# Two attentions over the batch elements in another form: one with tokens on the partitions, one in a single stretch of 260 columns with float32 products replaced by high and low parts

## What was changed

The shared function is replaced by two. The relative attention (`l3_attn`) now runs once over all 260 columns. Its input and its projection weights are split into a high and a low part in fp32r, and each projection is three fp32r matmuls. Of the 128 products of q and k, those of odd t are split too, the high part on ScalarE and the low part on GpSimd, and are added up by two fp32r matmuls over all 128 rows, with a shifted view of a padded `hsel`; those of even t stay float32. The projections of v follow the scores, under the softmax, which is made in two halves. The spreading matmul contracts 32 rows instead of 128 and writes four banks in turn; in every other group VectorE adds two of the four weighted values. The causal attention (`token_attention`) puts 128 tokens on the partitions, in eight tiles. Scores are sums along the free axis on VectorE, only the ten causal pairs are made, and TensorE adds and transposes the weighted values with the identity; VectorE works on the scores of a tile between steps of the softmax of the tile before. Its two weights are fetched during the layer norm ahead.

```diff
-def short_attention(chip, tag, by_pos, first, COL, chunks, nblk, scale, causal, relative, finish):
-
+def l3_attn(chip, tag):
...
+    C, NB, HD = AFTER_L2, 8, 64
+    QRING, RING, PRING, HRING, SUMS, DELAY = 3, 12, 10, 4, 3, 7
+    PARTS = 2
...
+    score_items = [(o, a, t) for o in range(NB) for a in range(POS) for t in range(POS)]
+    units = [(a, o, t) for a in range(POS) for o in range(NB) for t in range(POS)]
+    NS, NU = len(score_items), len(units)
+    NG = NU // POS
+    on_vector = lambda g: g % 2 == 1
...
+            def project(n):
+                i, o, t = items[n]
+                need(pe, kept, n - POS + 1 if n < NQK else n - 1)
+                pe.wait_ge(w_low_in, o + 1 if n < NQK else NB + 1)
+                out = pj[bank(n)][:, :]
+                for step, (wa, xa) in enumerate(((w_high, x_high), (w_high, x_low), (w_low, x_high))):
+                    mm = nc.tensor.matmul(out, wa[:, i, o, :], xa[:, t, :], start=step == 0, stop=step == 2)
+                mm.then_inc(proj_ps, 1)
+
+            def score(n):
+                o, a, t = score_items[n]
+                pe.wait_ge(prod_in, n + 1)
+                if t % 2:
+                    m = n // 2
+                    rows = hsel_r[:, o, 96 - 32 * a:96 - 32 * a + P]
+                    pe.wait_ge(prod_high_in, m + 1)
+                    nc.tensor.matmul(S[:, t, :], rows, prod_high[:, m % HRING, :], start=(o, a) == (0, 0), stop=False)
+                    pe.wait_ge(prod_low_in, m + 1)
+                    nc.tensor.matmul(S[:, t, :], rows, prod_low[:, m % HRING, :], start=False,
+                                     stop=(o, a) == (NB - 1, POS - 1)).then_inc(score_ps, 1)
+                else:
+                    nc.tensor.matmul(S[32 * a:32 * a + 32, t, :], hsel[:, o, :], prod[:, n % PRING, :],
+                                     start=o == 0, stop=o == NB - 1).then_inc(score_ps, 1)
+
+            def spread(n):
+                a, o, t = units[n]
+                need(pe, pv_in, n - POS + 1)
+                rows = slice(32 * a, 32 * a + 32)
+                nc.tensor.matmul(S[:, n % POS, :], psel[rows, o, :], parts[rows, t, :], start=True, stop=True).then_inc(bc_ps, 1)
...
+            for m in range(NS // 2):
+                pool.wait_ge(prod_high_in, m + 1)
+                need(pool, score_ps, 2 * (m - HRING) + 2)
+                nc.gpsimd.tensor_tensor(prod_low[:, m % HRING, :], prod[:, (2 * m + 1) % PRING, :], prod_high[:, m % HRING, :].bitcast(F32),
+                                        ALU.subtract).then_inc(prod_low_in, 1)
...
+            def high_part(m):
+                act.wait_ge(prod_in, 2 * m + 2)
+                need(act, score_ps, 2 * (m - HRING) + 2)
+                nc.scalar.activation(prod_high[:, m % HRING, :], prod[:, (2 * m + 1) % PRING, :], ACT.Copy).then_inc(prod_high_in, 1)
...
+            for n, (o, a, t) in enumerate(score_items):
+                dve.wait_ge(kept, per_block * o + 2 * max(a, t) + 2)
+                need(dve, score_ps, n - PRING + 1)
+                nc.vector.scalar_tensor_tensor(prod[:, n % PRING, :], k[:, o % QRING, t, :], rel(k_rel, a, t), q[:, o % QRING, a, :],
+                                               ALU.add, ALU.mult).then_inc(prod_in, 1)
...
+            def pair(g):
+                first = POS * g + 2
+                dve.wait_ge(pv_in, first + 2)
+                here = pv[:, first % RING, :]
+                nc.vector.tensor_tensor(here, here, pv[:, (first + 1) % RING, :], ALU.add).then_inc(pair_in, 1)
...
+                if n >= RING:
+                    dve.wait_ge(sum_in, n_sums[(n - RING) // POS + 1])
+                nc.vector.scalar_tensor_tensor(pv[:, n % RING, :], v[:, o, t, :], rel(v_rel, a, t), S[:, n % POS, :],
+                                               ALU.add, ALU.mult).then_inc(pv_in, 1)
+                if t == 1 and n >= POS and on_vector(n // POS - 1):
+                    pair(n // POS - 1)
...
+def token_attention(chip, tag, x, xn, h1, qkv_w, wo_w, fetched, n_fetched, scale):
 
     nc = chip.nc
+    HD, N, RING = P // N_HEAD, SEQ // P, 3
+    first_pair = [sum(POS - u for u in range(t)) for t in range(POS)]
+    PAIRS = sum(POS - t for t in range(POS))
+    pairs = lambda t: slice(first_pair[t], first_pair[t] + POS - t)
+    by_head = lambda a: a.rearrange("p s (h d) -> p s h d", d=HD)
+    cols = lambda n: slice(n * P, (n + 1) * P)
...
+            def project(n):
+                for t in range(POS):
+                    need(pe, qkv_in, POS * (n - 1) + t + 1)
+                    nc.tensor.matmul(pj[t][:, :], xn[:, t, cols(n)], qkv_w[:, :, 0, :], start=True, stop=True).then_inc(proj_ps, 1)
+
+            def gather(n):
+                pe.wait_ge(pv_in, POS * (n + 1))
+                need(pe, ov_in, n - 1)
+                for s in range(POS):
+                    for t in range(s + 1):
+                        mm = nc.tensor.matmul(o_ps[n % 2][:, s, :], pv[:, n % 2, first_pair[t] + s - t, :], chip.ident[:, :],
+                                              start=t == 0, stop=t == s)
...
+            def products(n):
+                dve.wait_ge(qkv_in, POS * (n + 1))
+                need(dve, score_in, POS * (n - 1))
+                for t in range(POS):
+                    kt = qkv[:, n % RING, t, 1, :].unsqueeze(1).broadcast_to([P, POS - t, P])
+                    nc.vector.tensor_tensor(prod[:, n % 2, pairs(t), :], qkv[:, n % RING, t:POS, 0, :], kt, ALU.mult).then_inc(prod_in, 1)
+
+            def scores(n):
+                dve.wait_ge(filled, 1)
+                need(dve, less_in, n - 1)
+                for t in range(POS):
+                    dve.wait_ge(prod_in, POS * n + t + 1)
+                    nc.vector.tensor_reduce(sc[:, n % 2, t:POS, t, :], by_head(prod[:, n % 2, pairs(t), :]), AX.X, ALU.add).then_inc(score_in, 1)
...
+            def weigh(n):
+                dve.wait_ge(p_in, n + 1)
+                need(dve, ov_ps, n - 1)
+                for t in range(POS):
+                    p = e[:, n % 2, t:POS, t, :].unsqueeze(3).broadcast_to([P, POS - t, N_HEAD, HD])
+                    vt = by_head(qkv[:, n % RING, t:t + 1, 2, :]).broadcast_to([P, POS - t, N_HEAD, HD])
+                    nc.vector.tensor_tensor(by_head(pv[:, n % 2, pairs(t), :]), p, vt, ALU.mult).then_inc(pv_in, 1)
...
+            for n in range(N + 3):
+                if n < N:
+                    products(n)
+                if 1 <= n < N + 1:
...
-                sp.wait_ge(l_in, 16 * len(copies))
+                for t, d in copies[2:]:
+                    sp.dma_start(t[:], d).then_inc(fetched, 16)
+                sp.wait_ge(l_in, 16 * 2)
...
-
-        short_attention(chip, tag, xn[:, :].rearrange("p (s c) -> p s c", s=POS), 0, COL, SEQ // COL, 1, 8 ** -0.5, True, False, finish)
+        by_pos = lambda a: a[:, :].rearrange("p (s c) -> p s c", s=POS)
+        token_attention(chip, tag, by_pos(chip.x), by_pos(xn), by_pos(h1), w[f"{tag}_qkv_w"], w[f"{tag}_wo_w"], fetched, 16 * 2, 8 ** -0.5)
```

More of the change, by code:

```diff
@@ L1255 @@
 N_HEAD = 16
-def short_attention(chip, tag, by_pos, first, COL, chunks, nblk, scale, causal, relative, finish):
+def l3_attn(chip, tag):
     nc = chip.nc
[L1262 to L1279, removed]
-    with ExitStack() as ctx:
[L1282 to L1305, removed]
-        block = ctx.enter_context(nc.Block())
@@ L1308, in _ @@
         @block.sync
         def _(sp):
[L1310 to L1313, removed]
+            for o in range(0, NB, 2):
+                sp.dma_start(qkv_w[:, 0:2, o:o + 2, :], chip.dram[f"{tag}_qkv_w"][:, 0:2, o:o + 2, :]).then_inc(qk_in[o // 2], 16)
+                if o == 0:
+                    for n in ("qkv_b", "hsel", "k_rel"):
+                        sp.dma_start(w[f"{tag}_{n}"][:], chip.dram[f"{tag}_{n}"]).then_inc(fixed_in, 16)
@@ L1315, in _ @@
+            sp.dma_start(qkv_w[:, 2, :, :], chip.dram[f"{tag}_qkv_w"][:, 2, :, :]).then_inc(v_w_in, 16)
+            for n in ("psel", "low", "v_rel", "wo_w", "out_b"):
+                sp.dma_start(w[f"{tag}_{n}"][:], chip.dram[f"{tag}_{n}"]).then_inc(late_in, 16)
         @block.tensor
         def _(pe):
[L1317 to L1362, removed]
@@ new lines, in spread, with out @@
+            def spread(n):
[3 more added lines that the diff above has]
+                nc.tensor.matmul(S[:, n % POS, :], psel[rows, o, :], parts[rows, t, :], start=True, stop=True).then_inc(bc_ps, 1)
+            def out(g):
+                a, o, _ = units[POS * g]
+                if o == 0:
+                    need(pe, out_in, a - 1)
+                pe.wait_ge(sum_in, n_sums[g + 1])
+                nc.tensor.matmul(pj[2 + a % 2][:, :], wo_w[:, o, :], pv_sum[:, g % SUMS, :], start=o == 0, stop=o == NB - 1).then_inc(wo_ps, 1)
@@ new lines, in _ @@
+            pe.wait_ge(x_low_in, 1)
+            pe.wait_ge(fixed_in, 16 * 3)
+            pe.wait_ge(hsel_in, 2)
+            per_block = NQK // NB
+            for n in range(per_block):
+                project(n)
```

(112 more changed lines are left out.)

277 lines of the change are left out of this document (177 added, 100 removed).

## The computation

```python
# in the layer "L1_ffn": heads of 8 channels, 4 groups that share k and v, causal over the 4 positions
qkv = jnp.einsum('sbh,oh->sbo', ln1, qkv_weight)
...
scores = jnp.einsum('bgqsd,bgtd->bgqst', qb, kb) * scale
causal = jnp.tril(jnp.ones((S, S), bool))
scores = jnp.where(causal, scores, jnp.finfo(scores.dtype).min)
attn = jax.nn.softmax(scores, axis=-1)
ao = jnp.einsum('bgqst,bgtd->bgqsd', attn, vb)
...
proj = jnp.einsum('sbh,oh->sbo', ao, proj_weight)
h1 = hidden_states + proj

# the layer "L3_attn": 16 heads of 64 channels, not causal, with embeddings of the distance in k and in v
qkv = inputs @ W_in.T + b_in
...
k_dist = k_dist_emb[dist]
v_dist = v_dist_emb[dist]
attn = jnp.einsum('bhsd,bhtd->bhst', q, k) + jnp.einsum('bhsd,std->bhst', q, k_dist)
attn = jax.nn.softmax(attn, axis=-1)
out = jnp.einsum('bhst,bhtd->bhsd', attn, v) + jnp.einsum('bhst,std->bhsd', attn, v_dist)
out = out.transpose(2, 0, 1, 3).reshape(slen, bsz, h * d)
return out @ W_out.T + b_out
```

## The kernel as it stood

| what | value |
| --- | --- |
| time, median of 3 runs | 4549.47 us (4534.43 to 4678.33) |
| the profiled execution | 4584.2 us, span 4582.4 us, cores from 4521.7 to 4582.4 us |
| granted TensorE clock of the cores, mean | 0.805 to 0.844 |
| busy in the span | PE 79%, PEld 46%, DVE 66%, ACT 50%, POOL 50% |
| causal attention (L1_ffn) | wait for weights 10.1 us, first q.k product at 1495.5 us, last weighted value at 1626.9 us |
| relative attention (L3_attn) | wait for weights 17.7 us, first projection at 3927.5 us, last sum of weighted values at 4191.3 us |

### Its profile

The page is one execution under the profiler, slowest core; times in us unless marked ns, Lnnn a source line. Parts: engine busy times, 40 slices in busy tenths (PEclk is TensorE's granted clock), DMA queues, the critical chain, the costliest instruction groups (busy, mean ns, idle before and its releaser), DMA issues. The chain is left out here.

```text
span 4582.4 us, 82077 instructions; the slowest of 8 cores (4521.7 to 4582.4 us)
## 1 busy us (share of the span) xinstructions
PE 3597.6 (79%) x29828; PEld 2117.8 (46%) x29828; DVE 3018.2 (66%) x4629; ACT 2270.7 (50%) x4434; POOL 2291.2 (50%) x2071
## 2 busy tenths in 40 slices
PE   5677787786887549946588888888989898796977
PEld 2122223331222226614366666666767676354655
DVE  5999972458997665456477767666676764456543
ACT  3644443136554117621266666666666665211655
POOL 0699960006993107704276666565666563034633
PEclk8688897796767769968799998998878777765877
DMA  1232210002331000022132232222323121100000
GB/s 43 43 74 69 71 40 24 10 2 68 101 97 35 2 21 1 1 102 65 52 116 73 73 96 75 86 90 74 104 74 100 61 76 48 38 1 25 1 21 3
DMA packets 107905, 246.80 MB, mean 54 GB/s; under 512 B 20311, under 2 KB 37407, under 8 KB 105330
## 3 DMA queue, kind: packets, MB, share of 16 engines
q1 hardware_dynamic: 106546, 238.41, 17.0%
q0 software_dynamic: 960, 3.15, 0.2%
HBM read 190.11 MB, written 51.39 MB: 53 GB/s over the span
## 5 line engine op out<-in xcount | busy, mean ns | idle before, releaser
L3306 POOL TENSOR_TENSOR L_ffn_t<-L_ffn_t 128x512 f32<-128x512 f32 x328 | 420.5, 1282 | 580.2 <-DVE L_ffn_t L3363 579.9
L497 PE MATMUL L_attn_Y<-L_attn_hC,ident 128*128 128x512 f32 x768 | 506.9, 765 | 38.9 <-POOL L_attn_hC L575 32.8
L3361 DVE TENSOR_TENSOR L_ffn_t<-L_ffn_A,L_ffn_tabs_in 128x512 f32<-128x512 f32 x328 | 224.8, 685 | 266.1 <-issue 198.4
L517 ACT ACTIVATE L_attn_dA<-L_attn_dt,L_attn_A 128x512 f32<-128x512 f32 x384 | 257.0, 688 | 224.1 <-DVE L_attn_h L656 220.3
L3317 POOL TENSOR_TENSOR L_ffn_t<-L_ffn_t,L_ffn_rn 128x512 f32<-128x512 f32 x328 | 352.5, 1075 | 24.6 <-POOL L_ffn_rn L3312 0.4
L568 POOL TENSOR_TENSOR L_attn_dBx<-L_attn_dtx,L_attn_Bs 128x512 f32<-128x512 f32 x256 | 318.1, 1267 | 6.2 <-DVE L_attn_h L656 6.0
L3161 ACT ACTIVATE L_ffn_sq<-L_ffn_A 128x512 f32<-128x512 f32 x328 | 195.9, 597 | 243.2 <-PE L_ffn_A L2997 241.5
L3015 PE MATMUL L_ffn_T<-ident,L_ffn_t 128*128 128x128 f32 x1312 | 234.1, 309 | 91.1 <-ACT L_ffn_oT L3210 60.7
L2997 PE MATMUL L_ffn_A<-L_ffn_w_high,L_ffn_h_high 128*128 128x512 f32 x496 | 261.3, 527 | 45.2 <-DVE L_ffn_w_low L3404 29.9
L486 PE MATMUL L_attn_Cb<-L_attn_parts,L_attn_pick 64*128 64x512 f32 x256 | 153.4, 599 | 166.8 <-DVE L_attn_hC L666 130.9
L3015 PEld LDWEIGHTS L_ffn_T<-ident,L_ffn_t 128*128 128x128 f32 x1312 | 179.0, 157 | 169.6 <-issue 78.2
(11 more groups left out here) (458 smaller groups left out, 9381.4 us busy)
## 6 DMA issues: line engine op xcount, KB each, us to landing
L_ffn_vs<-L_ffn_vd SPq DMA_DIRECT2D x552, 128.0 KB
L_attn_Bs<-L_attn_Brows SPq DMA_DIRECT2D x128, 512.0 KB, 4.4
L_ffn_vd<-L_ffn_vn SPq DMA_DIRECT2D x64, 512.0 KB, 2.6
L_ffn_wqkv_in<-in_L_ffn_wqkv SPq DMA_DIRECT2D x6, 1536.0 KB, 7.9
L_ffn_tabs_in<-in_L_ffn_tabs SPq DMA_DIRECT2D x8, 512.0 KB, 7.1
L_ffn_wo_in<-in_L_ffn_wo SPq DMA_DIRECT2D x6, 512.0 KB, 9.3
L_ffn_vd<-L_ffn_vn SPq DMA_DIRECT2D x8, 384.0 KB, 3.0
L_ffn_w_in<-in_L_ffn_w SPq DMA_DIRECT2D x6, 384.0 KB, 3.3
```

The source lines that it names most:

```text
L497: nc.tensor.matmul(Y[o][:, half(s)], chip.ident[:, :], hC[:, k % HC, :], start=state(s) == 0, stop=state(s) == NS - 1).then_inc(Y_ps, 1)
L517: nc.scalar.activation(dA[k % DA][:, :], dt[:, o, span(s)], ACT.Exp, scale=A[:, o, state(s):state(s) + 1]).then_inc(dA_in, 1)
L3306: nc.gpsimd.tensor_tensor(now, now, t2[:, g % 2, :, :, :], ALU.add).then_inc(sum_in, 1)
L3361: nc.vector.tensor_tensor(t1[:, g % GRING, :, :, :], x, table(0), ALU.mult).then_inc(t1_in, 1)
```

## Measured

Run time went down by 3.0%.

The changed kernel takes 4405.38 us (median of 5 runs, 4387.76 to 4454.66), the kernel before 4554.96 us (5 runs). The ratio is 0.9696, with a 95% interval of 0.961 to 0.978: 3.0% faster. Some executions of every kernel run in a slower state, in which the cores of one die show a lower granted clock, so each ratio here is of the faster runs alone and need not be that of the medians. The profiled execution has a span of 4403.5 us against 4582.4 us. Part of that difference is the clock elsewhere: on core 6, whose mean granted clock was the same in both traces (0.844 and 0.846), the span fell from 4521.7 to 4389.1 us, by 132.6 us.

The account below looks back on a forecast made before the run. TensorE was taken to bound the relative attention's scores and VectorE the causal attention. The relative part's 193 us against 284 (91 less) and the causal part's 118 against about 148 (30 less) gave 4428 us, range 4385 to 4480.

Parts of the forecast that it names:

- The total and its split: Whole kernel: 30 us less from the causal attention and 91 from the relative one, together 121 us, so 4428 us.
- VectorE's price in the causal attention: Causal attention: VectorE is the limit, 1115 ns per two-SBUF-operand tensor_tensor of 512 columns; 13 us a tile, eight tiles 105.
- The pace of the relative attention's scores: Relative attention's score part: TensorE busy without a gap; projections 35 us, odd products 23, even 38, some 95, taken as 88.
- What a split product saves: Relative attention's score part: 64 odd products of two fp32r matmuls take 23 us, 64 even ones of 0.6 us take 38.
- Spreading: Relative attention: formerly a TensorE-VectorE round trip at clock 0.50; now VectorE takes 67 us, TensorE's output projections add some: 74.
- 91 us: Relative attention's forecast saving: its parts sum to 193 us in the new form against 284 before.
- The way to the other side: Relative attention: odd scores' way over ScalarE and GpSimd stalls TensorE, clock drops to 0.50, whole gain lost, 4560 us.

## Afterwards

### Why the prediction was right, and where its sums were not

**What caused the gain.** The kernel went from 4554.96 to 4405.38 us (ratio 0.9696, 0.961 to 0.978) because both attentions became shorter, each by its own means. With the causal attention alone in its new form the kernel took 0.983 of the time before (0.975 to 0.991), with the relative one alone 0.9816 (0.977 to 0.986). On a core whose mean clock was the same in both traces, the causal stretch, layer norm to layer norm, shrank by 70.4 us and the relative one by 61.7, of a span that fell by 132.6. In the causal stretch VectorE, which sets the pace there, has 30 us less to do (76.5 us instead of 106.5) and stands idle for 40 us less: it works on the scores of the next tile between the steps of the softmax, where in each of the four chunks before TensorE waited 13 us for the softmax. In the relative one 27 us came from the spreading of the weights, which four PSUM banks in place of two explain: with two banks again the weighted values took 102.9 us instead of 72.5. Another 26.5 us came between the first projection and the first weighted value. Splitting the products into high and low parts gives little of it, as with all products float32 again the whole stretch grew by only 3 to 4 us; what the fp32r projections and the single stretch of 260 columns each give there was not tried.

**The total and its split.** 4428 us was forecast, with 4385 to 4480 as the range, and 4405 came. The forecast gave 30 us to the causal attention and 91 to the relative one. The causal half gave 70, and the relative half gave 82 us on the core that was read for the forecast and 62 on one at full clock. So the total hides an error of 40 us in the first half and up to 30 the other way in the second. That it came so close is luck in part.

**VectorE's price in the causal attention: mis-sized.** The forecast rightly named VectorE as the limit there. In the middle of the part it works without a gap, with TensorE close behind (length, then busy us of TensorE, its weight loads, VectorE, ScalarE, GpSimd, and the clock; core 0):

```profile
1514.00:1524.00 10.00, 9.15 (x39) 6.03 (x38) 10.00 (x25) 3.46 (x7) 0.00 (x0) 0.81 0.00 1
```

But a tile was priced at 13 us, eight of them at 105. From the fifth tile on a tile starts every 8.0 us (here the starts of the four products of a tile, done in 1.68 us), and VectorE is busy for 65.1 of the 80 us from 1480 to 1560, 8.1 us a tile. These 5 us, times eight, are the 40 that were missing.

```profile
1512.26 1.68 DVE L1646 TENSOR_TENSOR L_ffn_prod<-L_ffn_qkv 128x512 f32<-128x512 f32 x4
...
1520.27 1.68 DVE L1646 TENSOR_TENSOR L_ffn_prod<-L_ffn_qkv 128x512 f32<-128x512 f32 x4
...
1528.29 1.68 DVE L1646 TENSOR_TENSOR L_ffn_prod<-L_ffn_qkv 128x512 f32<-128x512 f32 x4
```

They have two sources.

The first is the price of one operation. A tensor_tensor with both operands in SBUF was taken at 1115 ns for 512 columns, the mean of eight operations of the old kernel. It takes 680 ns. The mean mixed two kinds, as the old kernel's timeline on core 0 shows (start, duration, engine, line):

```profile
1555.97 2.67 POOL L1377 TENSOR_TENSOR L_ffn_pv_sum<-L_ffn_pv_sum,L_ffn_pv 128x512 f32<-128x512 f32 x2
...
1557.43 1.76 DVE L1540 TENSOR_TENSOR x<-x,L_ffn_h 128x512 f32<-128x512 f32 x1
...
1561.59 0.69 DVE L1540 TENSOR_TENSOR x<-x,L_ffn_h 128x512 f32<-128x512 f32 x1
```

The first one started while GpSimd was at its two additions and took 1.76 us; the second, with GpSimd idle, took 0.69. The new causal attention leaves GpSimd idle. With 60 additions put on GpSimd during it, the same products of 512 columns took 1.75 us when they began during one of them, and the stretch grew from 94.7 to 141.0 us: the price that the forecast took belongs to a kernel with a busy GpSimd. The Trainium skill (SBUF — State Buffer, section "SBUF: two separate sides") says that VectorE and GpSimd share one pair of ports, which the one that starts first holds for a whole instruction, and that a VectorE operation with two inputs in SBUF needs it against a GpSimd operation that reads SBUF. The products agree with it, 0.28 us growing to 1.35 at 128 columns when they begin during a GpSimd operation; so does an addition of 512 columns that began 0.01 us ahead of GpSimd's and took 0.68 us, while GpSimd's took 1.80. The sums, with one input, agree too (0.67 us in both cases), and so do the 128 weighted values of the new relative attention with one operand in PSUM, which stayed between 0.473 and 0.486 us with GpSimd busy for three quarters of the time. With the durations that the new kernel shows, a tile adds up to 9.5 us (1.9 of products, 1.9 of sums, 1.9 of weighing, 2.4 of softmax steps, 1.4 of additions) in place of 13: 3.6 us less a tile. Of these 2.6 are the products, the weighing and the additions; the softmax steps and the sums were taken 1.0 too high.

The second source is that durations were added up as if one operation began where the one before ended. The trace shows them overlapping: the four products of a tile last 0.68, 0.55, 0.41 and 0.28 us, 1.92 in all, and are done in 1.68. That takes the 9.5 us of the 19 operations of a tile down to 8.0.

**The pace of the relative attention's scores: right, its size in part by a guess.** Scores were said to run at TensorE's pace. The forecast's terms gave 95 us, and 88 was taken for a somewhat higher clock than the 0.81 that had been read. The granted clock was 1.00, and from the first matmul to the end of the scores the part took 91.0 us on the same core (87.1 from the first product to the last). The trace of the new kernel alone leaves the pace open, as VectorE was just as full (20.00 of 20 us), its products stretched to 724 ns by GpSimd's subtractions. Without those subtractions VectorE's products took 490 ns and it waited, and the products' part shrank by 3 to 4 us only.

**What a split product saves: overrated.** Two fp32r matmuls at 0.36 us in place of a float32 product at 0.6 should have saved 0.24 us each, 15 us for 64. With all products float32 the part took 93.3 us, and with the split matmuls but without the subtractions that make the low parts 83.5: 9.8 us, 0.15 each. The subtractions slow VectorE and bring the part to 86.6, so that 6.7 us are left of it, and 3.1 of the whole stretch on core 6.

**Spreading: right in its time, its limit in part.** It was described as a round trip between TensorE and VectorE, and its new form was forecast at 74 us, 67 of them VectorE's; it took 74.7 from the first weighted value to the last output matmul. That there was a round trip to shorten is shown: with two PSUM banks instead of four the weighted values took 102.9 us instead of 72.5, and 99.8 in the two chunks before. So the four banks, and not the halved number of matmuls, go with the 27 us that this part saved. But the sum let VectorE set the pace of the new form, with a part for TensorE's output projections on top, and the trace shows TensorE full at a clock of 0.50 (19.95 of 20 us) and VectorE busy for 16.21. Which of the two sets the pace there was not tried, so that the 74 us were met is luck in part. The product of 0.42 us was read from an operation with a constant at 256 columns; it takes 0.48 here, but 128 of them overlap into 54.7 us, 0.43 each.

**Why the relative half saved less than 91 us.** The new part was forecast at 193 us and took 200 on that core (10.0 to the first matmul, 91.0 to the end of scores, 23.4 for v and softmax, 74.7, 1.2). Its time before, 284 us, was read on a core whose clock in the scores was 0.81; a core at 1.00 took 273.7 us over the stretch between the norms, where that one took 293.0.

**The way to the other side.** That the way over ScalarE and GpSimd would stall TensorE did not happen: VectorE can run up to ten products ahead, and TensorE's low matmuls waited 1.3 us in all for GpSimd.

### What to carry to other kernels

- A mean duration of a VectorE operation on two SBUF operands is a price only with the state of GpSimd beside it. Look at its minimum and maximum, and ask whether GpSimd will be idle or busy where the new code runs.
- Price a chain of VectorE operations by the distance of their starts in a busy stretch of a trace, not by adding up their durations: here a tile of 19 operations adds up to 9.5 us and takes 8.0.
- Where two engines show no idle time, take the suspect's load away before blaming it: here a slowdown of VectorE by 29 us was worth 3 in its part and 6 in the whole stretch.
- Before making a matmul cheaper, count the PSUM banks of its loop. Two more of them go with 27 us here, and the high and low parts of the products, with their work on three engines, with 3.

### What the runs showed of the hardware that was not expected

- A VectorE operation on two SBUF operands that begins during a GpSimd addition of 1.3 us waits for what is left of it. With 1.2 us left that is 1.07 us more, whatever the operation's size: products of 128, 256, 384 and 512 columns took 1.35, 1.48, 1.62 and 1.75 us instead of 0.28, 0.42, 0.55 and 0.68. In proportion small operations lose most. One that begins just ahead of GpSimd's loses nothing, and GpSimd's then takes 1.80 us: two of five products of 512 columns and two additions to `x` did so.
- VectorE operations that follow each other without a wait overlap in the trace by 0.07 to 0.08 us each.
- A full TensorE doesn't mean a high clock. In the scores it was busy for 20.00 of 20 us at a granted clock of 1.00, in the spreading part for 19.95 of 20 at 0.50. There the spreading matmuls contract 32 rows and 52 records fit in 20 us, against 128 rows and 105 records in the scores; before the change, with 128 rows and 63 records, the clock was 0.50 too. Why it stays low was not tried. The Trainium skill (TensorE: Matmul & The Clock Gate, Part 1) says that the gate follows how busy the array has recently been; the busy share on the profile's page does not tell the two parts apart.
- A scalar_tensor_tensor whose scalar is a column took longer than one with a constant: 480 ns at 260 columns with the embedding, where the causal attention's in the kernel before took 419 at 256 with 0.0.
